# Transposing the normalized attention rows by DMA from the sync queue instead of on TensorE

## The edit

The 24 transposes per pair and the four copies out of PSUM are gone. Instead the sync queue issues two DMA transposes per pair, one for each 128-row block `j`; each takes both parts (128 x 1536 f16, 384 KB) from `a16` to `at`. Each block has a semaphore of its own (`att0`, `att1`), which `merge(j)` waits for. On the sync queue the two calls stand at the head of each stage's order, with the loads behind them.

```diff
-            def transpose_a(off, j, z):
...
-                for c in range(6):
-                    mm = pe.transpose(poh[:, c * P:(c + 1) * P], a16[:, q, j, z, c * P:(c + 1) * P], ident[:, :])
-                mm.then_inc(S["atp"], 1)
...
             def merge(off, j):
...
-                wait(pe, "atv", 2 * p + 2)
+                if j == 0:
+                    wait(pe, "h1d", p)
+                    wait(pe, "cpd", p - 1)
+                    wait(pe, "lgd", p)
+                wait(pe, f"att{j}", 16 * (p + 1))
...
             def transpose_r(off):
...
-                wait(pe, "atv", 2 * (p + 1) + 1 if live(p + 1) else 0)
...
-            def evac_a(off, j):          # VectorE
-                wait(v, "atp", 4 * p + 2 * j + 2)
-                v.tensor_copy(at[:, j, 1, :, :], poh[:, 0:6 * P]...).then_inc(S["atv"], 1)
...
             def high_a(off, b):          # ScalarE
...
                 if b == 0:
-                    wait(a, "atp", 4 * (p - 1))
+                    wait(a, "att0", 16 * (p - 1))
+                    wait(a, "att1", 16 * (p - 1))
...
-            def evac_a(off, j):          # ScalarE
-                wait(a, "atp", 4 * p + 2 * j + 1)
-                a.activation(at[:, j, 0, :, :], poh[:, 0:6 * P]..., ACT.Copy).then_inc(S["ata"], 1)
...
+            def turn_a(off, j):          # sync queue
+                p, q = s - off, (par + off) % 2
+                if not live(p):
+                    return
+                wait(sp, "asl", 4 * p + 2 * j + 2)
+                wait(sp, "wod", 2 * (p - 1) + j + 1)
+                wait(sp, f"att{j}", 16 * p)
+                sp.dma_start(at[:, j, :, :, :].rearrange("p z c q -> p (z c) q"), a16[:, q, j, :, :].rearrange("p z n -> p (z n)"),
+                             transpose=True).then_inc(S[f"att{j}"], 16)
...
             if s == 0:
                 wait(sp, "init", 1)
+            turn_a(2, 0)
+            load_res(1)
+            turn_a(2, 1)
+            load_vi(0)
             load_h(-2)
-            load_res(1)
-            load_vi(0)
             store_v(0)
             store_h(2)
```

More of the change, by code:

```diff
@@ L581, in build @@
         names = """hin_ld hres_ld stat rst xna xnh x16r xtp xte pjd pjh pjl sd mxd exd phd phi pli pll ptd ptv pvd
-            rid ond ash asl atp ata atv wod h1d st2 l2r l2n l2h l2l x2p x2e rtd dld erd mhd cud cpd sld sldi dspi dsp outd vil vst
+            rid ond ash asl att0 att1 wod h1d st2 l2r l2n l2h l2l x2p x2e rtd dld erd mhd cud cpd sld sldi dspi dsp outd vil vst
             kcp kic lgd init chain pchain""".split()
@@ L860, in step_pe @@
                 item(0, 0)
-                transpose_a(2, 0, 0)
                 item(0, 1)
@@ L866, in step_pe @@
                 item(0, 2)
-                transpose_a(2, 0, 1)
                 scores(1, 1)
@@ L876, in step_pe @@
                 transpose_p(1, 1)
-                transpose_a(2, 1, 0)
                 scores(1, 2)
                 item(0, 5)
-                transpose_a(2, 1, 1)
                 item(0, 6)
@@ L899, in step_pe @@
             else:
-                scores(1, 0); transpose_p(2, 6); transpose_a(2, 0, 0); pv(2, 5); item(0, 0); transpose_p(2, 7); item(0, 1); scores(1, 1)
-                transpose_a(2, 0, 1); pv(2, 6); transpose_p(1, 0); pv(2, 7); transpose_p(1, 1); transpose_r(3); scores(1, 2); pv(1, 0)
-                router(3); item(0, 2); transpose_a(2, 1, 0); transpose_p(1, 2); pv(1, 1); transpose_p(1, 3); item(0, 3); transpose_a(2, 1, 1)
+                scores(1, 0); transpose_p(2, 6); pv(2, 5); item(0, 0); transpose_p(2, 7); item(0, 1); scores(1, 1)
+                pv(2, 6); transpose_p(1, 0); pv(2, 7); transpose_p(1, 1); transpose_r(3); scores(1, 2); pv(1, 0)
+                router(3); item(0, 2); transpose_p(1, 2); pv(1, 1); transpose_p(1, 3); item(0, 3);
                 scores(1, 3); merge(2, 0); merge(2, 1); transpose_p(1, 4); item(0, 4); scores(0, 0); pv(1, 2); pv(1, 3)
-                transpose_p(1, 5); item(0, 5); count(3); transpose_p(1, 6); pv(1, 4); transpose_a(1, 0, 0); item(0, 6); pv(1, 5)
-                transpose_p(1, 7); transpose_a(1, 0, 1); scores(0, 1); pv(1, 6); pv(1, 7); transpose_r(2); item(0, 7); transpose_p(0, 0)
-                transpose_p(0, 1); item(0, 8); router(2); pv(0, 0); scores(0, 2); transpose_a(1, 1, 0); pv(0, 1); transpose_a(1, 1, 1)
+                transpose_p(1, 5); item(0, 5); count(3); transpose_p(1, 6); pv(1, 4); item(0, 6); pv(1, 5)
+                transpose_p(1, 7); scores(0, 1); pv(1, 6); pv(1, 7); transpose_r(2); item(0, 7); transpose_p(0, 0)
+                transpose_p(0, 1); item(0, 8); router(2); pv(0, 0); scores(0, 2); pv(0, 1);
                 transpose_p(0, 2); item(0, 9); merge(1, 0); scores(0, 3); merge(1, 1); transpose_p(0, 3); pv(0, 2); transpose_p(0, 4)
-                count(2); pv(0, 3); transpose_p(0, 5); pv(0, 4); transpose_p(0, 6); transpose_a(0, 0, 0); pv(0, 5); transpose_a(0, 0, 1)
-                transpose_p(0, 7); pv(0, 6); transpose_r(1); pv(0, 7); router(1); transpose_a(0, 1, 0); transpose_a(0, 1, 1); merge(0, 0)
+                count(2); pv(0, 3); transpose_p(0, 5); pv(0, 4); transpose_p(0, 6); pv(0, 5);
+                transpose_p(0, 7); pv(0, 6); transpose_r(1); pv(0, 7); router(1); merge(0, 0)
                 merge(0, 1); count(1); transpose_r(0); router(0); count(0)
@@ L1008, in norm_x @@
                     v.tensor_scalar(xn[:, j, :], hin[:, q, j, :], mv[:, j, 0:1], rstd[:, j:j + 1], ALU.subtract, ALU.mult).then_inc(S["xna"], 1)
-            def evac_a(off, j):
-                p = s - off
-                if not live(p):
-                    return
-                wait(v, "atp", 4 * p + 2 * j + 2)
-                v.tensor_copy(at[:, j, 1, :, :], poh[:, 0:6 * P].rearrange("p (c q) -> p c q", c=6)).then_inc(S["atv"], 1)
             def residual(off):
@@ L1309, in step_dve @@
                 evac(2, 7)
-                evac_a(2, 0)
                 low(0, 1)
@@ L1329, in step_dve @@
                 place_img(5, 3)
-                evac_a(2, 1)
                 evac(1, 1)
@@ L1365, in step_dve @@
                 pick(4); inv_both(4); evac(2, 7); slot(4); fill(4); address(4); start_at(3); send_to(4)
-                next_ids(4); place_img(4, 0); place_img(4, 1); rowmax(1, 2); rowmax(1, 3); evac_a(2, 0); inv(2, 3); evac(1, 0)
+                next_ids(4); place_img(4, 0); place_img(4, 1); rowmax(1, 2); rowmax(1, 3); inv(2, 3); evac(1, 0)
                 norm(2, 3); evac(1, 1); low(0, 0); rowmax(1, 4); logits(3); rowmax(1, 5); top(3); place_img(4, 2)
                 top_at(3); low(0, 1); evac(1, 2); inv(1, 0); evac(1, 3); norm(1, 0); chosen(3); shift(3)
-                one_hot(3); evac_a(2, 1); place_img(4, 3); place_img(4, 4); rowmax(1, 6); rowmax(1, 7); low(0, 2); low(0, 3)
+                one_hot(3); place_img(4, 3); place_img(4, 4); rowmax(1, 6); rowmax(1, 7); low(0, 2); low(0, 3)
                 place_img(4, 5); total(3); inv_total(3); place_img(4, 6); residual(2); shares(3); stats2(2); both(3)
@@ L1372, in step_dve @@
                 norm(1, 1); rowmax(0, 1); counted(3); evac(1, 5); norm_h(2); low(0, 5); evac(1, 6); inv(1, 2)
-                evac(1, 7); norm(1, 2); evac_a(1, 0); rowmax(0, 2); rowmax(0, 3); inv(1, 3); pick(3); norm(1, 3)
+                evac(1, 7); norm(1, 2); rowmax(0, 2); rowmax(0, 3); inv(1, 3); pick(3); norm(1, 3)
                 slot(3); low(0, 6); address(3); evac(0, 0); send_to(3); evac(0, 1); logits(2); start_at(2)
                 top(2); next_ids(3); top_at(2); shift(2); chosen(2); one_hot(2); rowmax(0, 4); rowmax(0, 5)
-                inv(0, 0); low(0, 7); norm(0, 0); evac_a(1, 1); evac(0, 2); low(0, 8); low(0, 9); total(2)
+                inv(0, 0); low(0, 7); norm(0, 0); evac(0, 2); low(0, 8); low(0, 9); total(2)
                 rowmax(0, 6); rowmax(0, 7); inv_total(2); shares(2); residual(1); evac(0, 3); stats2(1); evac(0, 4)
                 inv(0, 1); aggr2(1); norm(0, 1); var_h(1); counted(2); evac(0, 5); both(2); pick(2)
-                norm_h(1); evac(0, 6); inv(0, 2); inv_both(2); norm(0, 2); slot(2); evac_a(0, 0); evac(0, 7)
+                norm_h(1); evac(0, 6); inv(0, 2); inv_both(2); norm(0, 2); slot(2); evac(0, 7)
                 fill(2); address(2); start_at(1); send_to(2); inv(0, 3); next_ids(2); norm(0, 3); logits(1)
                 top(1); top_at(1); shift(1); chosen(1); one_hot(1); total(1); inv_total(1); shares(1)
-                both(1); inv_both(1); fill(1); next_ids(1); evac_a(0, 1); residual(0); stats2(0); counted(1)
+                both(1); inv_both(1); fill(1); next_ids(1); residual(0); stats2(0); counted(1)
                 aggr2(0); pick(1); var_h(0); slot(1); start_at(0); address(1); send_to(1); norm_h(0)
@@ L1485, in evac_x @@
                              pjh[0][:, 0:6 * P].rearrange("p (j b c) -> p j b c", j=2, b=3), ACT.Copy).then_inc(S["xte"], 1)
-            def evac_a(off, j):
-                p = s - off
-                if not live(p):
-                    return
```

(14 more changed lines are left out.)

## The computation

```python
h = L0_tok(x, ...)                                   # (32, 16, 192)
h = jnp.concatenate([h, txt], axis=1)                # (32, 144, 192)
h = h + attn(layernorm(h), W_Q, W_K, W_V, W_O)
h = h + moe(layernorm(h), Wr, w1, b1, w2, b2)

# attn, after the softmax:
attn = einsum('hbqs,hbsv->hbqv', soft, V)
multi_head = transpose(attn, (1, 2, 0, 3)).reshape(B, S, -1)   # rows of 768
out = einsum('nd,bqn->bqd', W_O, multi_head)                    # contracted over 768
```

## Baseline

| | |
|---|---|
| time, median of 3 runs | 820.41 us (820.3 to 820.84) |
| profiled execution: span | 817.7 us |
| TensorE busy | 725.8 us (89%), 9539 matmuls |
| VectorE busy | 645.1 us (79%) |
| ScalarE busy | 587.3 us (72%) |
| GpSimd busy | 510.5 us (62%) |
| DMA, mean over the span | 78 GB/s |
| copies `at<-po`, ScalarE | 36, 830 ns each |
| copies `at<-po`, VectorE | 36, 557 ns each |
| transposes `po<-ident,a`, TensorE | 432, from 131.2 to 581.8 us |

### One profiled run, no edit

How to read it: one execution, slowest core, us unless ns; L and a number is a source line. 1 busy time by engine, 2 the same in 40 slices (tenths; PEclk the granted TensorE clock), 3 DMA queues, 4 the chain that set the end, 5 groups by cost and what they waited for, 6 DMA issues and landing times. The chain is left out here.

```text
span 817.7 us, 25417 instructions
## 1 busy us (share of the span) xinstructions
PE 725.8 (89%) x9539; PEld 607.0 (74%) x9539; DVE 645.1 (79%) x1848; ACT 587.3 (72%) x1383; POOL 510.5 (62%) x612
## 2 busy tenths in 40 slices
PE   3599489999999999999999999988408999999994
PEld 3599367888888888888888888776305777777774
DVE  6883378899999999999999999998654666667651
ACT  1866268888888888888888888876235766767761
POOL 7846525566577877778777777767650454445455
PEclk9799799999999999999999999999857999999998
DMA  8954113111011212112121213410006656665333
GB/s 281 231 139 89 48 60 106 36 39 41 12 47 52 56 31 56 49 48 71 28 53 49 57 37 104 127 31 19 23 19 187 133 116 146 147 148 93 32 34 34
DMA packets 97034, 63.60 MB, mean 78 GB/s; under 512 B 48046, under 2 KB 91547, under 8 KB 96656
## 3 DMA queue, kind: packets, MB, share of 16 engines
q1 hardware_dynamic: 85648, 51.24, 24.0%
q0 software_dynamic: 11264, 10.74, 8.2%
HBM read 39.60 MB, written 24.15 MB: 78 GB/s over the span
## 5 line engine op out<-in xcount | busy, mean ns | idle before, releaser
L1606 POOL TENSOR_TENSOR pl<-p,ph 128x384 f16<-128x384 f32 x144 | 131.0, 916 | 51.1 <-ACT ph L1448 50.2
L1936 POOL DMA_INDIRECT out<-y,tok x56 | 91.6, 1636 | 111.9 <-DVE y L1904 93.4
L1430 ACT ACTIVATE p<-sps,nm 128x144 f32<-128x144 f32 (+1 forms) x432 | 129.4, 391 | 17.4 <-DVE nm L922 15.2
L1915 DVE TENSOR_TENSOR h<-g,h 128x432 f16<-128x432 f32 x96 | 58.4, 608 | 69.4 <-ACT h L1866 69.0
L686 PE MATMUL pj<-xt,wqkvh 128*128 128x256 f16 x648 | 107.6, 275 | 4.6 <-DVE qk L960 3.4
L1655 POOL DMA_INDIRECT xg_d<-rows,sli x64 | 66.2, 1034 | 43.9 <-DVE sli L1250 33.6
L932 DVE COPY pt<-ptp 128x896 f16<-128x896 f16 (+1 forms) x144 | 86.5, 606 | 0.9 <-PE ptp L748 0.2
L922 DVE TENSOR_REDUCE nm<-sps 128x3 f32<-128x432 f32 (+1 forms) x144 | 81.7, 589 | 3.3 <-PE sps L732 3.1
L686 PE MATMUL pj<-xt,wqkvl 128*128 128x256 f16 x432 | 83.2, 275 | 0.0
L960 DVE SCALAR_TENSOR_TENSOR qk<-pj,qk 128x512 f16<-128x512 f32 x108 | 72.1, 681 | 13.1 <-ACT qk L1413 13.1
L1413 ACT ACTIVATE qk<-pj 128x512 f16<-128x512 f32 x108 | 65.1, 627 | 22.5 <-PE pj L686 22.4
(11 more groups left out here) (251 smaller groups left out, 2396.2 us busy)
## 6 DMA issues: line engine op xcount, KB each, us to landing
stage<-in_L_ffn_w SPq DMA_DIRECT2D x16, 384.0 KB, 6.0
xg_d<-zbuf SPq DMA_DIRECT2D x8, 588.0 KB, 6.1
xg<-xg_d SPq DMA_DIRECT2D x8, 588.0 KB, 4.2
stage<-in_L_ffn_w SPq DMA_DIRECT2D x8, 576.0 KB, 6.1
out<-h SPq DMA_DIRECT2D x36, 96.0 KB
vi<-vimg_d SPq DMA_DIRECT2D x192, 16.2 KB
hin<-in_txt SPq DMA_DIRECT2D x16, 192.0 KB, 3.0
hres<-in_txt SPq DMA_DIRECT2D x16, 192.0 KB, 3.2
```

The source lines that it names most:

```text
L1430: i = a.activation(p32[:, u % 2, r, lo:SEQ], sps[u % 2][:, r * SEQ + lo:(r + 1) * SEQ], ACT.Exp, bias=nm[:, u % 2, r:r + 1])
L1606: g.tensor_tensor(pl[:, u % 2, :, :], p32[:, u % 2, :, IT:SEQ], ph[:, u % 2, :, :], ALU.subtract).then_inc(S["pll"], 1)
L1936: g.indirect_dma_start(out, bass.IndirectOffsetOnAxis(ap=tok[0:n, 1 - par, u, :], axis=0), y2[0:n, 1 - par, u, :], None, compute_op=ALU.ad ...
```

## Measured

The kernel now needs 1.6% less time.

With the change the kernel takes 807.31 us (median, 806.84 to 808.53), against 820.48 us for the kernel before on the same chip: ratio 0.984, 95% interval 0.9826 to 0.9854. The profiled execution spans 804.9 us, 12.8 us less than the one of before.

What follows compares the result with a forecast made beforehand. The prediction took TensorE and VectorE to bound the attention's full stages together. It summed 820.4 - 17 (gain) + 4.5 (last pair's transfer latency) to about 808 us, with a range of 795 to 850.

Steps and rivals of the forecast that it cites:

- the smaller of what they were freed of is the gain: Full stages: TensorE freed of 1.3 us and VectorE of 1.1 per pair; the smaller, over 18 pairs, is 20 us.
- 17 us of gain for the sum: Attention, 18 pairs: of 20 us freed some 15 to 18 show, the rest going to waits between engines; 17 was subtracted.
- the transposes to land just in time for the merge: Full stages: transposes land in 6 to 7 us, as plain 384 KB transfers take 6.0; some 7 us are left before block 1's merge.
- 4.5 us for the last pair: Last pair's merge, without slack: a wait of 6 us in place of 1.6 costs about 4.5 us.
- The rival: Full-stage merges: transposes landing in 12 us hold TensorE 5 us per stage, about 880 us; chance of any slowdown over 0.2%: 0.40.
- the estimated 15.7 us: DMA transposes: twelve 128 x 128 blocks in series at the skill's 1309 ns each, putting the time further out than the rival.

## Review

### Why the prediction came out near the time, and which of its terms were off

The main cause: in the fifteen full stages TensorE and VectorE are both nearly full, and the change freed both, TensorE of 1.28 us per stage and VectorE of 1.05. The stage fell from 26.18 to 25.30 us, by 0.88, which over the fifteen is 13.2 us, as much as the whole kernel gained. With TensorE's transposes alone put back a stage took 26.13 us and the kernel 819.76 us, with two copies out of PSUM per pair alone put on VectorE again 26.12 us and 817.39 us: either one returns nearly the whole of the stage's gain. For TensorE the cause is thereby shown, since its idle time was then down to 3.6 us of 391.9. For VectorE it is shown that the copies cost this time, but not that their load alone does: by estimate some 3.4 of the 12.3 us that they added to the stretch came from TensorE's granted clock, which fell twice after waits of 1.61 us for VectorE (to 0.54 and 0.58 over about 4 us each), and the copies also delayed the logits and the residual. With two copies of about the old length per pair put back on ScalarE the kernel took 807.46 us, no change.

- The prediction said that TensorE and VectorE bound the attention together, so that the smaller of what they were freed of is the gain. The runs above bear this out, with the reservation just made on VectorE.
- It took 17 us of gain for the sum, out of 15 to 18. This term was too large. The full stages gave 13.2 us and the run-up to the first merge 1.1, 14.3 together. The prediction took 1.1 us for each of 18 pairs and allowed up to a quarter for waits; measured were 0.88 us for 15 stages, and the last pairs, in the drain, gave nothing net. What is missing stands in the trace: TensorE was freed of 19.1 us in that stretch, and its idle time grew from 4.1 to 10.0, most of all in its waits for VectorE to free the projection banks (1.1 us before, 5.9 after) and for ScalarE's exponentials (none before, 3.2 after).
- It expected the transposes to land just in time for the merge, in some 6 us. They land in 4.1 us, with some 3 us to spare before the merge. When each was done twice, TensorE waited at the merge in nearly every stage and the kernel took 847.7 us, so the room is real and small.
- It charged 4.5 us for the last pair, whose merge has nothing to hide the transfer. This term was too large too. In the chain at the end the way from the low part to the merge grew from 1.6 to 4.5 us, 2.9 more, since the transfer took 4.4 us and not 6; the merge behind it became 1.0 us shorter, as block 0 could be merged ahead. The drain as a whole grew by 2.1 us. With the last block put back on TensorE the kernel took 803.73 us, about 4 less, which shows that this latency is paid in full at the end.
- The two errors, 2.7 us too much gain and 2.4 us too much cost, have opposite signs and nearly cancel: 808 forecast, 807.31 measured. The closeness of the total is partly luck; the signs and the order of the terms are what held.
- The rival, a transpose that lands in 12 us and makes the kernel slower by some 60, did not come about: the landing took 4.1 us, against 6.2 for a plain load of the same size from DRAM. The Trainium skill (VectorE: DVE Perf Modes, The three transpose paths) gives 1309 ns for one 128 x 128 block by DMA; here twelve blocks landed in 4.1 us, 0.34 us each, so they do not add up one after the other to the estimated 15.7 us. The mechanism as such is sound: with each transpose done twice, one after the other, the kernel was 27 us slower than before.

### What to carry to other kernels

Where two engines are both over 95% busy in a stage, taking work from one alone may be worth next to nothing (here 0.05 to 0.06 us per stage for either one); count what each is freed of, take the smaller, and expect some of it (here a sixth, 1.05 us freed and 0.88 gained per stage) to come back as waits between them. While the DMA engines have room (here their share in the full stages went from 0.21 to 0.41), a DMA transpose counts by its latency: it is free where its result is wanted late (here 7 us after its input is ready, for a transfer of 4), and it is paid in full at the end of a pipeline, where the last block is better turned on TensorE. When a load is put back to test a theory, read its duration in the trace before its time is read.

### What the runs showed of the hardware that was not expected

Two VectorE instructions per pair with both inputs and the output in SBUF were added to the changed kernel, which then took 847.82 us. Each took 0.54 us at its shortest, but ten of the 36 took 3.92 us, beside GpSimd at work: the one looked at, from 319.34 us on, ended 0.42 us after a run of five GpSimd tensor instructions, 319.73 to 322.84 us, had ended. VectorE's copies out of PSUM, those of the kernel before and those put back in its place, never took more than 0.56 us. The Trainium skill (SBUF — State Buffer, SBUF: two separate sides) tells of a port pair that VectorE and GpSimd share, held as a lock by the one that started first, also against a VectorE instruction with two SBUF inputs. The trace agrees in that VectorE waits for GpSimd; but here the wait covered five GpSimd instructions, not one, and VectorE's row starts ahead of the first of them. That a shared port is the cause was not shown by a run of its own.

After 5.9 us without work, while it waited for the last transfer, TensorE ran its next 18 matmuls at a granted clock of 0.50 (1.2 GHz), in 3.06 us; the same 18 took 1.65 us at 1.00 (2.4 GHz) when that block was turned on TensorE instead. From the end of the block's low part to the end of its merge it was 7.6 us by DMA and 3.9 by TensorE; so 1.4 of the 3.7 us between them lay in the merge after the wait.
